# The first attention of a four-layer gated cross-attention kernel, in units of four heads of one batch

## The chip, the cores and the metric

One core of one Trainium2 chip. The metric is the device time of one execution in microseconds (us). The program has one launch and works in float32, in part as sums of a high and a low part (float32r) that TensorE multiplies in one pass.

## What is computed

Eight batches of 128 tokens with 256 columns (`x`), eight contexts of 128 tokens with 128 columns (`ctx`). Four layers, each a cross-attention and a feed-forward part with a gated residual. The change is in the first attention, with 16 heads of 128:

```python
xn = _layernorm(x)
q = (xn @ Wq).reshape(B, Sq, 16, 128);  q = rmsnorm(q, gq)      # eps 1e-5, over the 128 columns of a head
k = (ctx @ Wk).reshape(B, Skv, 16, 128); k = rmsnorm(k, gk)
v = (ctx @ Wv).reshape(B, Skv, 16, 128)
scores = einsum('bqhd,bkhd->bhqk', q, k) * 128**-0.5
attn = softmax(scores, axis=-1)
out = einsum('bhqk,bkhd->bqhd', attn, v).reshape(B, Sq, 2048)
x = x + tanh(g_xattn[0]) * (out @ Wo)
```

Behind it come the first feed-forward part (weights packed in four bits with block scales, 2048 wide), an attention with 16 heads of 16 and a second key set (DCA), an 8-bit product, an attention with 8 key heads and a mask, a feed-forward part of 704, an attention with rotated positions and a mixture of 16 experts.

## The kernel before

The work is written out by hand for five engines (`@block.sync`, `tensor`, `scalar`, `gpsimd`, `vector`), each with its own order, tied by semaphores. There are 16 stages `n`; stage n is layer part `n // 2` on the batches 0 to 3 (n even) or 4 to 7 (n odd), so 512 tokens. PSUM has eight banks of 128 x 512 float32. Values and output weights are multiplied once (`weight_products`, L549), so that a head needs only `ctx` and the product `out_w[0]`.

The first attention is `keys0` and `wide(0)`, `wide(1)` on each engine:

- `keys0` (TensorE L536, ScalarE L1258, VectorE L2055): for a batch and four heads, keys = context times `Wk` (L542, 512 columns) in banks 2 and 3 by turns; ScalarE squares them (L1265) and copies them to `heads` in H (L1266); VectorE sums the squares (L2059). All 16 products of four batches run before the head loop; those of batches 4 to 7 run between the output products of stage 0. `scale_keys0` (L2063) takes the roots with small VectorE operations; VectorE multiplies two heads by them, GpSimd the others (L1662).
- `wide` (TensorE L566, ScalarE L1279, GpSimd L1640, VectorE L2077): loop over 16 heads, a unit being one head of four batches. TensorE projects the queries turned (128 columns of a head x 512 tokens, six matmuls of high and low parts, L616, bank 0), turns the keys (L627, bank 1), adds up squared queries by a product with a matrix of ones (L641, bank 6), makes the scores (L652, banks 2 and 3 by turns), turns the weights three heads later (L667, bank 4) and multiplies by the context (L678, banks 5 and 7 by turns). ScalarE copies and squares the queries (L1310, L1316), copies the turned keys with the scale `gqk` (L1318) and the turned weights (L1325), and takes four exponentials with bias `neg_max` and scale `q_rstd`, which sum their rows (L1333). GpSimd takes the query root (L1677) and divides by the row sums (L1694). VectorE takes the maxima (L2113), multiplies them by the root (L1915), inverts the row sums (L2102) and copies each head's result into `heads` (L2132). Output products (L590) follow after the last heads.
- `unpack` (VectorE, L2041): four operations of 512 columns make a piece of the feed-forward weights, in 16 steps of stage 0 and 8 of stage 1. `moments`, `normalise`, `angles`, `rotations` and `residual` are VectorE's other work in these stages.

Helpers record many operations under one line: L1908 is `tensor_tensor`, L1911 and L1912 `tensor_scalar`, L1915 `scalar_tensor_tensor` on VectorE; L452 is a load on SyncE's queue, in the order in which the loads are written. After stage 1, `ffn(2)` begins; its first matmul (L849) needs split weights: ScalarE makes the high part (L1396, after the outputs of stage 1), GpSimd the low part (L1860).

The order of TensorE in a step i is: project head i; turn keys i; sums and scores of head i - 1; turn weights i - 3; context product i - 4.

## Time and profile before

| | us |
|---|---|
| median of 3 runs | 1146.59 (1146.18 to 1155.82) |
| profiled execution | 1150.55 |
| its span, first to last instruction | 1148.50 |
| first projection of queries / first feed-forward matmul, from the span's start | 40.2 / 308.8 |
| TensorE, VectorE, ScalarE, GpSimd busy in the span | 1039.3, 707.4, 613.4, 353.1 |

All positions in time are counted from the span's start. "Busy" is the time in which an engine has an instruction under way; TensorE's matmuls overlap, so a matmul's own duration is longer than its share of a row of them. The granted clock is TensorE's, as a share of 2.4 GHz.

### The profile page before, as it was taken

To read this page: it belongs to the slowest core of one execution; us is meant where nothing else is said; L and a number is where in the kernel's file an instruction comes from. 1 tells how busy PE (TensorE), PEld (TensorE's weight loads), DVE (VectorE), ACT (ScalarE), POOL (GpSimd) and SP (SyncE) were. 2 spreads that over 40 slices of the span, in tenths; PEclk is the share of its full clock that TensorE was granted. 3 is DMA by queue.
4 is the path that set the end of the run, shared out by engine and by line. 5 is a ranking of instruction groups with operands and counts; after the bars stand their busy time and mean duration, and the time that the engine had idled before them with its cause. 6 is when DMAs were issued, how large, how long until landed. Compare 5 with 4: busy or idle time off the path is not lost.

```text
span 1148.5 us, 18005 instructions
## 1 busy us (share of the span) xinstructions
PE 1039.3 (90%) x6140; PEld 814.6 (71%) x6148; DVE 707.4 (62%) x1508; ACT 613.4 (53%) x1996; POOL 353.1 (31%) x372
## 2 busy tenths in 40 slices
PE   6778898999999899878878999998879998799998
PEld 2677775889787788655567999995545655576775
DVE  4688833776267631256776555655767876865645
ACT  5756654785232211277855555553448998563442
POOL 0555411663265350056322321120122222750000
PEclk9999999999999999989999999999989999899899
DMA  8111100000100000220023000000020000000000
GB/s 310 37 37 48 45 20 0 1 19 25 52 1 1 1 1 1 79 106 1 2 82 144 1 1 2 1 1 27 1 108 1 2 2 2 0 1 1 19 1 19
DMA packets 14152, 34.49 MB, mean 30 GB/s; under 512 B 4080, under 2 KB 7792, under 8 KB 13040
## 3 DMA queue, kind: packets, MB, share of 16 engines
q1 hardware_dynamic: 14064, 33.35, 8.3%
q8 instruction: 51, 0.84, 0.3%
q14 instruction: 37, 0.30, 0.1%
HBM read 32.30 MB, written 1.05 MB: 29 GB/s over the span
## 4 chain that ended last, share of the span: by engine, by line
PE 69%; DVE 18%; ACT 6%; POOL 3%; issue 3%; DMA 1%; DVEq 0%; SPq 0%; ACTq 0%; POOLq 0%
PE bank L849 7%; PE bank L946 6%; PE bank L590 5%; PE bank L747 5%; PE bank L914 5%; PE bank L882 4%; PE bank L1094 4%; PE bank L715 3%; PE bank L1110 3%; PE bank L759 2%; PE bank L725 2%; PE bank L542 2%; PE bank L616 2%; DVE R L1912 2%; PE bank L1133 2%
## 5 line engine op out<-in xcount | busy, mean ns | idle before, releaser
L1566 ACT ACTIVATE S<-bank,n_max 128x128 f32<-128x128 f32 (+1 forms) x320 | 112.7, 437 | 6.3 <-DVE n_max L2527 6.3
L1566 ACT ACTIVATION_READ_ACCUMULATOR S<-bank,n_max 128x1 f32 x320 | 87.0, 281 | 0.0
L1333 ACT ACTIVATE S<-bank,neg_max,q_rstd 128x128 f32<-128x128 f32 x128 | 57.0, 458 | 50.6 <-DVE neg_max L1915 50.6
L2527 DVE TENSOR_REDUCE n_max<-bank 128x4 f32<-128x512 f32 (+1 forms) x96 | 60.0, 654 | 37.4 <-PE bank L1094 36.8
L1714 POOL TENSOR_TENSOR S<-S,row_sum 128x512 f32<-128x512 f32 x32 | 33.3, 1040 | 137.6 <-DVE row_sum L1908 137.6
L1421 ACT ACTIVATE S<-bank 128x512 f32<-128x512 f32 x32 | 19.1, 597 | 99.0 <-PE bank L849 99.0
L1908 DVE TENSOR_TENSOR S<-bank,S 128x512 f32<-128x512 f32 x32 | 22.1, 691 | 76.3 <-PE bank L849 75.0
L1742 POOL TENSOR_TENSOR H<-A,consts 128x448 f32<-128x448 f32 (+1 forms) x32 | 31.7, 994 | 111.8 <-PE bank L1094 75.5
L747 PE MATMUL bank<-A,H 128*128 128x256 f32 x256 | 61.1, 381 | 2.9 <-DVE H L2175 2.9
L882 PE MATMUL bank<-Bw,S 128*128 128x256 f32 x256 | 61.9, 387 | 0.0
L1110 PEld LDWEIGHTS bank<-consts,S 128*128 128x128 f32 (+1 forms) x328 | 36.5, 143 | 34.7 <-issue 21.4
L1378 ACT ACTIVATE S<-bank,neg_max 128x128 f32<-128x128 f32 x128 | 45.2, 365 | 29.6 <-DVE neg_max L1912 29.2
L590 PE MATMUL bank<-A,H 128*128 128x256 f32 x256 | 57.3, 380 | 1.3 <-DVE q_var L1911 1.3
L1094 PE MATMUL bank<-H,X 32*128 32x512 f32 (+1 forms) x192 | 55.2, 640 | 2.6 <-POOL H L1742 2.1
L1908 DVE TENSOR_TENSOR S<-bank,H 128x512 f32<-128x512 f32 (+1 forms) x48 | 33.1, 690 | 39.5 <-PE bank L928 32.0
L1677 POOL TENSOR_TENSOR q_rstd<-q_var,minus_half 128x4 f32<-128x4 f32 x32 | 32.2, 1007 | 80.9 <-DVE q_var L1911 80.9
L882 PEld LDWEIGHTS bank<-Bw,S 128*128 128x128 f32 x256 | 49.1, 194 | 8.4 <-issue 1.4
L590 PEld LDWEIGHTS bank<-A,H 128*128 128x128 f32 x256 | 48.0, 190 | 9.1 <-DVE q_var L1911 1.4
L1110 PE MATMUL bank<-consts,S 128*128 128x128 f32 (+1 forms) x328 | 47.4, 286 | 5.8 <-DVE x_sb L1915 2.7
L747 PEld LDWEIGHTS bank<-A,H 128*128 128x128 f32 x256 | 46.1, 190 | 8.9 <-DVE H L2175 4.0
L1515 ACT ACTIVATE S_r<-S 128x512 fp32r<-128x512 f32 (+1 forms) x48 | 30.3, 632 | 39.9 <-DVE S L1908 39.9
L946 PE MATMUL bank<-S_r,A_r 128*128 128x512 f32 x128 | 49.9, 440 | 0.2 <-DVE S_r L1908 0.2
(357 smaller groups left out, 3015.8 us busy)
## 6 DMA issues: line engine op xcount, KB each, us to landing
Bw<-in_L_wo SPq DMA_DIRECT2D x2, 2048.0 KB, 12.2
Bw<-in_moe_w SPq DMA_DIRECT2D x1, 3072.0 KB, 13.9
A<-in_moe_w SPq DMA_DIRECT2D x1, 2992.0 KB, 10.2
A<-in_L_wq SPq DMA_DIRECT2D x1, 2048.0 KB, 12.3
Bw<-in_L_wqT SPq DMA_DIRECT2D x1, 2048.0 KB, 7.7
x_sb<-in_x SPq DMA_DIRECT2D x2, 512.0 KB, 8.7
A<-in_L_wk SPq DMA_DIRECT2D x1, 1024.0 KB, 7.8
Bw<-in_L_wvT SPq DMA_DIRECT2D x1, 1024.0 KB, 6.1
```

What stands on the lines that cost most here:

```text
L590: mm = nc.tensor.matmul(bank[6 + b // 2][:, (b % 2) * D:(b % 2 + 1) * D], heads[:, h, b * P:(b + 1) * P], out_w[s][:, h, :], start=(h == 0 ...
L747: mm = nc.tensor.matmul(bank[6 + b // 2][:, (b % 2) * D:(b % 2 + 1) * D], L2_heads[j % 4][:, b * P:(b + 1) * P], out_w[4][:, h, :], start= ...
L849: mm = nc.tensor.matmul(bank[2 * which + i % each][:, :], weights[:, f, :], x[:, f, :], start=(f == 0 and q == 0), stop=(f == 1 and q == 2))
L882: mm = nc.tensor.matmul(bank[6 + b // 2][:, (b % 2) * D:(b % 2 + 1) * D], gated[m % 4][0:w, b * P:(b + 1) * P], ff0_down[0:w, m, :], start ...
L914: mm = nc.tensor.matmul(bank[i % 2][0:w, :], weights[:, f, cols], x[:, f, :], start=(f == 0 and q == 0), stop=(f == 1 and q == 2))
L946: mm = nc.tensor.matmul(bank[6 + f][:, :], weights, h, start=(m == 0 and q == 0), stop=(m == size - 1 and q == 2))
L1094: mm = nc.tensor.matmul(dst[:, 0:w], nqT[bt % 2][rows, f * P:(f + 1) * P], kbd[f][rows, 0:w], start=True, stop=True)
L1110: mm = nc.tensor.transpose(bank[na.pt_bank[gi]][0:w, u * P:(u + 1) * P], np_ring[s][na.np_slot[gi]][:, u * w:(u + 1) * w], ident)
L1333: e = nc.scalar.activation(p_ring[h % 4][:, cols], bank[2 + h % 2][:, cols], ACT.Exp, bias=neg_max[:, h, b:b + 1], scale=q_rstd[:, h, b:b ...
L1566: e = nc.scalar.activation(p[:, cols], bank[na.s_bank[gi]][:, cols], ACT.Exp, bias=n_max[:, slot, 4 * j + u:4 * j + u + 1], accum_out=tota ...
L1908: return nc.vector.tensor_tensor(o, a, b, op)
L2527: nc.vector.tensor_reduce(top, sc, AX, ALU.max, negate=True).then_inc(n_nb, 1)
```

## The change

One run of 32 units replaces both stages. Unit i is batch `i // 4` with heads `4 * (i % 4)` to `+ 3`; the four slots of a bank are four heads, no longer four batches. For unit i:

- Keys and queries are both projected with tokens as rows (128 tokens x 512 columns of four heads), keys in bank 0, queries in bank 1. ScalarE squares both, VectorE sums both, GpSimd takes both roots with two operations each, and VectorE multiplies both when it reads the bank. The product with ones is gone, as are the stored keys. The queries have to be turned now: keys and queries are turned through bank 2, one after the other, a unit later.
- The scores have bank 3 alone. The exponentials have no scale operand; VectorE's maximum is negated by the reduction itself.
- The context product is one matmul of 512 columns in bank 5, copied by ScalarE; a unit's output products (four heads) follow a unit later inside the loop.
- The query weights and the tokens of x are split in pieces (a quarter of the weights in each of the first units; x batch by batch). Loads of keys and queries are split so that the first 512 columns come first, and small loads that aren't needed at once go behind the large ones.
- The weight products are made in steps 2 and 3. The 24 pieces of the 4-bit weights are unpacked in steps 5 to 28, each in two halves with other work between. Moments, normalisation and residuals stand at steps 1, 3, 9, 12, 20, 22, 28.
- The feed-forward part's first weights are split, and the sine is taken, before stage 1's outputs are waited for; `rotations` moves into `ffn(2)` at i = 13.

The core of the diff, without the lines removed; those are those of `keys0`, `scale_keys0`, `wide` and `unpack` described above. Tables and loads:

```diff
+        L0_PRODUCTS = {2: range(0, 4), 3: range(4, 8)}
+        L0_X_AT = {6: (1, 0), 7: (1, 1), 24: (2, 0), 26: (2, 1)}
+        L0_X_SPLIT_AT = {0: 1, 1: 2, 2: 3, 10: 4, 14: 5, 18: 6, 22: 7}
+        UNPACK_AT = {i: i - 5 for i in range(5, 29)}
...
+            load(L0_wk[:, 0:512], dram["L0_wk"][:, 0:512], "wk0")
+            wq = dram["L0_wq"].rearrange("p (f n) -> p f n", f=2)
+            load(L0_wq[:, :, 0:512], wq[:, :, 0:512], "wq0")
+            load(gates[:, 0:4], dram["g_xattn"].partition_broadcast(P), "gate")
+            load(gates[:, 4:8], dram["g_ffn"].partition_broadcast(P), "gate")
+            load(gqk[:, 0:1], dram["gq"], "gate")
+            load(gqk[:, 1:2], dram["gk"], "gate")
+            load(L0_wk[:, 512:2048], dram["L0_wk"][:, 512:2048], "wk1")
+            load(L0_wq[:, :, 512:2048], wq[:, :, 512:2048], "wq1")
+            load(Bw[:, 6144:8192], dram["L0_wvT"], "wvo0")
+            load(Bw[:, 8192:12288], dram["L0_wo"], "wvo0")
+            load(x_sb[:, CB:B, :], dram["x"][CB:B].rearrange("b p d -> p b d"), "x1")
             load(qn_col[:, 0:1], dram["qn_w_col"], "rows")
             load(qn_col[:, 1:2], dram["qn_b_col"], "rows")
```

TensorE:

```diff
+            def layer0():
+                for i in range(BOTH + 5):
+                    if i < BOTH:
+                        b, g = divmod(i, 4)
+                        cols = slice(512 * g, 512 * g + 512)
+                        pe.wait_ge(ld["wk1" if i else "wk0"], 16)
+                        if i:
+                            pe.wait_ge(k_scaled, i)
+                        nc.tensor.matmul(bank[0][:, :], ctxT[:, b, :], L0_wk[:, cols], start=True, stop=True)\
+                            .then_inc(k_mm, 1)
...
+                    j = i - 1
+                    if 0 <= j < BOTH:
+                        pe.wait_ge(k_scaled, j + 1)
+                        if j:
+                            pe.wait_ge(qT_cp, j)
...
+                        for m in range(4):
+                            mm = nc.tensor.transpose(bank[2][:, m * P:(m + 1) * P],
+                                                     L0_keys[j % 2][:, m * P:(m + 1) * P], ident)
+                        mm.then_inc(kT_mm, 1)
+                    if i < BOTH:
+                        pe.wait_ge(x0_low, b + 1)
+                        pe.wait_ge(wq_low, min(i, 3) + 1)
+                        if i:
+                            pe.wait_ge(q_scaled, i)
...
+                                mm = nc.tensor.matmul(bank[1][:, :], x, weights,
+                                                      start=(f == 0 and q == 0), stop=(f == 1 and q == 2))
+                        mm.then_inc(q_mm, 1)
+                    j = i - 1
+                    if 0 <= j < BOTH:
+                        pe.wait_ge(q_scaled, j + 1)
+                        pe.wait_ge(kT_cp, j + 1)
+                        for m in range(4):
+                            mm = nc.tensor.transpose(bank[2][:, m * P:(m + 1) * P],
+                                                     L0_queries[j % 2][:, m * P:(m + 1) * P], ident)
+                        mm.then_inc(qT_mm, 1)
+                    if i in L0_PRODUCTS:
+                        products0(L0_PRODUCTS[i])
+                    j = i - 2
+                    if 0 <= j < BOTH:
+                        pe.wait_ge(qT_cp, j + 1)
+                        if j:
+                            pe.wait_ge(ex, j)
+                        for m in range(4):
+                            cols = slice(m * P, (m + 1) * P)
+                            mm = nc.tensor.matmul(bank[3][:, cols], L0_qT[j % 2][:, cols], L0_kT[j % 2][:, cols],
+                                                  start=True, stop=True)
+                        mm.then_inc(s_mm, 1)
...
+                    j = i - 3
+                    if 0 <= j < BOTH:
+                        pe.wait_ge(p_norm, j + 1)
+                        if j:
+                            pe.wait_ge(pt_cp, j)
+                        for m in range(4):
+                            mm = nc.tensor.transpose(bank[4][:, m * P:(m + 1) * P],
+                                                     p_ring[j % 4][:, m * P:(m + 1) * P], ident)
+                        mm.then_inc(pt_mm, 1)
+                    j = i - 4
+                    if 0 <= j < BOTH:
+                        b, g = divmod(j, 4)
+                        pe.wait_ge(ot_cp, j + 1)
+                        if j == 0:
+                            pe.wait_ge(pre_cp, 8)
+                        if b in (4, 6) and g == 0:
+                            pe.wait_ge(resid_done[0], b // 2 - 1)
+                        for m in range(4):
+                            h = 4 * g + m
+                            mm = nc.tensor.matmul(bank[6 + b // 2 % 2][:, (b % 2) * D:(b % 2 + 1) * D],
+                                                  L0_heads[j % 2][:, m * P:(m + 1) * P], out_w[0][:, h, :],
...
+                    if i in L0_X_AT:
+                        pe.wait_ge(qT_cp, i)
+                        transpose_x(*L0_X_AT[i])
+                    j = i - 3
+                    if 0 <= j < BOTH:
+                        pe.wait_ge(pt_cp, j + 1)
+                        if j:
+                            pe.wait_ge(ot_cp, j)
+                        nc.tensor.matmul(bank[5][:, :], ctx_tok[:, j // 4, :], pt_ring[j % 2],
+                                         start=True, stop=True).then_inc(ot_mm, 1)
```

ScalarE:

```diff
+            def layer0():
+                act.wait_ge(ld["gate"], 64)
+                nc.scalar.activation(tg[:, :], gates[:, :], ACT.Tanh).then_inc(tg_ready, 1)
+                for i in range(BOTH + 5):
+                    j = i - 4
+                    if 0 <= j < BOTH:
+                        act.wait_ge(ot_mm, j + 1)
+                        nc.scalar.activation(L0_heads[j % 2], bank[5][:, :], ACT.Copy).then_inc(ot_cp, 1)
+                    if i < BOTH:
+                        act.wait_ge(k_mm, i + 1)
+                        if i:
+                            act.wait_ge(k_red, i)
+                        nc.scalar.activation(L0_squares[0], bank[0][:, :], ACT.Square).then_inc(k_sq, 1)
+                    if i == 0:
+                        high_wq(0)
+                        for f in range(2):
+                            copy_xT(0, f)
+                        high_x0(0)
+                        act.wait_ge(gqk_set, 1)
+                    j = i - 1
+                    if 0 <= j < BOTH:
+                        act.wait_ge(kT_mm, j + 1)
+                        nc.scalar.activation(L0_kT[j % 2], bank[2][:, :], ACT.Copy, scale=gqk[:, 2:3]).then_inc(kT_cp, 1)
+                    if i < BOTH:
+                        act.wait_ge(q_mm, i + 1)
+                        if i:
+                            act.wait_ge(q_red, i)
+                        nc.scalar.activation(L0_squares[1], bank[1][:, :], ACT.Square).then_inc(q_sq, 1)
+                    if i < 3:
+                        high_wq(i + 1)
+                    if i in L0_X_SPLIT_AT:
+                        high_x0(L0_X_SPLIT_AT[i])
+                    j = i - 1
+                    if 0 <= j < BOTH:
+                        act.wait_ge(qT_mm, j + 1)
+                        nc.scalar.activation(L0_qT[j % 2], bank[2][:, :], ACT.Copy).then_inc(qT_cp, 1)
+                    for u in L0_PRODUCTS.get(i, ()):
+                        copy_product(0, u)
+                    j = i - 3
+                    if 0 <= j < BOTH:
+                        act.wait_ge(pt_mm, j + 1)
+                        nc.scalar.activation(pt_ring[j % 2], bank[4][:, :], ACT.Copy).then_inc(pt_cp, 1)
+                    j = i - 2
+                    if 0 <= j < BOTH:
+                        act.wait_ge(nb, j + 1)
+                        for m in range(4):
+                            cols = slice(m * P, (m + 1) * P)
                             e = nc.scalar.activation(
+                                p_ring[j % 4][:, cols], bank[3][:, cols], ACT.Exp,
+                                bias=neg_max[:, slot(j), m:m + 1],
+                                accum_out=row_sum[:, slot(j), m:m + 1])
                         e.then_inc(ex, 1)
+                    if i in L0_X_AT:
...
+                    if i == BOTH:
+                        act.wait_ge(q_mm, BOTH)
+                        high_x(2)
```

GpSimd:

```diff
+                def root(total, red, u):
+                    pool.wait_ge(red, u + 1)
+                    nc.gpsimd.tensor_scalar(total, total, 1.0 / P, 1e-5, ALU.mult, ALU.add).then_inc(g_chain, 1)
+                    chained[0] += 1
+                    pool.wait_ge(g_chain, chained[0])
+                    return nc.gpsimd.tensor_tensor(total, total, minus_half.broadcast_to([P, CB]), ALU.pow)
+                pool.wait_ge(g_chain, 1)
+                low_wq(0)
+                low_x0(0)
+                for i in range(BOTH + 3):
+                    j = i - 3
+                    if 0 <= j < BOTH:
+                        pool.wait_ge(rs, j + 1)
+                        v = p_ring[j % 4].rearrange("p (m k) -> p m k", m=4)
+                        nc.gpsimd.tensor_tensor(v, v, broadcast(row_sum[:, slot(j), :], [P, 4, P]), ALU.mult)\
+                            .then_inc(p_norm, 1)
+                    if i < BOTH:
+                        root(k_ss[:, slot(i), :], k_red, i).then_inc(k_root, 1)
+                        if i < 3:
+                            low_wq(i + 1)
+                        root(q_rstd[:, slot(i), :], q_red, i).then_inc(q_root, 1)
+                    if i in L0_X_SPLIT_AT:
+                        low_x0(L0_X_SPLIT_AT[i])
```

VectorE:

```diff
+                    if i < BOTH:
+                        dve.wait_ge(k_sq, i + 1)
+                        nc.vector.tensor_reduce(k_ss[:, slot(i), :], L0_squares[0].rearrange("p (m d) -> p m d", m=4), AX,
+                                                ALU.add).then_inc(k_red, 1)
...
+                    if piece:
+                        unpack_bits(*piece)
+                    if i < BOTH:
+                        dve.wait_ge(q_sq, i + 1)
+                        nc.vector.tensor_reduce(q_rstd[:, slot(i), :], L0_squares[1].rearrange("p (m d) -> p m d", m=4), AX,
+                                                ALU.add).then_inc(q_red, 1)
+                    j = i - 2
+                    if 0 <= j < BOTH:
+                        top = neg_max[:, slot(j), :]
+                        dve.wait_ge(s_mm, j + 1)
+                        nc.vector.tensor_reduce(top, bank[3][:, :].rearrange("p (m k) -> p m k", m=4), AX,
+                                                ALU.max, negate=True).then_inc(nb, 1)
+                    if i < BOTH:
+                        dve.wait_ge(k_root, i + 1)
+                        tt(L0_keys[i % 2].rearrange("p (m d) -> p m d", m=4),
+                           bank[0][:, :].rearrange("p (m d) -> p m d", m=4),
+                           k_ss[:, slot(i), :].unsqueeze(2).broadcast_to([P, 4, P]), ALU.mult).then_inc(k_scaled, 1)
+                        dve.wait_ge(q_root, i + 1)
+                        tt(L0_queries[i % 2].rearrange("p (m d) -> p m d", m=4),
+                           bank[1][:, :].rearrange("p (m d) -> p m d", m=4),
+                           q_rstd[:, slot(i), :].unsqueeze(2).broadcast_to([P, 4, P]), ALU.mult).then_inc(q_scaled, 1)
+                    if piece:
+                        unpack_scale(*piece)
+                    j = i - 2
+                    if 0 <= j < BOTH:
+                        dve.wait_ge(ex, j + 1)
+                        nc.vector.reciprocal(row_sum[:, slot(j), :], row_sum[:, slot(j), :]).then_inc(rs, 1)
...
+                    if i == 1:
+                        dve.wait_ge(ld["x1"], 16)
+                        moments(1)
+                    if i == 3:
+                        normalise(1)
+                    if i == 9:
                         angles()
+                    if i == 12:
+                        residual(0, 0)
+                    if i == 20:
+                        residual(0, 1)
+                        dve.wait_ge(resid_done[0], 2)
+                        moments(2)
+                    if i == 22:
+                        normalise(2)
+                    if i == 28:
+                        residual(1, 0)
```

## Rows read from the trace of the kernel before

**Rows 1.** Windows: start:end, length, busy us of PE, PEld, DVE, ACT, POOL, granted clock.

```profile
0.00:40.20 40.20, 29.06 (x80) 14.50 (x81) 23.19 (x56) 26.42 (x47) 7.57 (x9) 1.00 0.73 247
40.20:150.80 110.60, 92.63 (x632) 82.15 (x633) 87.56 (x178) 67.31 (x198) 55.08 (x48) 0.98 0.13 39
150.80:203.00 52.20, 47.42 (x193) 33.14 (x192) 19.98 (x37) 23.69 (x43) 7.36 (x5) 0.97 0.00 1
...
203.00:273.90 70.90, 69.20 (x532) 64.48 (x531) 52.91 (x127) 56.91 (x176) 41.89 (x41) 1.00 0.03 9
```

**Rows 2.** Chain of waits, second head loop: start us, us, engine and line.

```profile
261.07 1.38 PE bank L616 x6
266.00 1.38 PE bank L616 x6
...
270.94 0.89 PE bank L641 x8
271.83 0.89 PE bank L652 x8
272.72 0.44 PE bank L667 x4
...
274.05 3.46 PE bank L590 x16
```

**Rows 3.** Chain of waits, first head loop, one head to the next.

```profile
107.20 1.02 POOL q_rstd L1677
...
112.80 1.02 POOL q_rstd L1677
```

**Rows 4.** Chain of waits, end of the attention.

```profile
288.93 17.38 PE bank L590 x80
...
308.80 1.57 PE bank L849 x4
```

**Rows 5.** Timeline of TensorE, two key products: start, duration us.

```profile
174.84 1.88 PE L542 MATMUL bank<-A,ctxT 128*128 128x512 f32 x4
```

**Rows 6.** Timeline: GpSimd's normalisation and VectorE's scaled maximum beside it.

```profile
255.17 1.04 POOL L1694 TENSOR_TENSOR S<-S,row_sum 128x512 f32<-128x512 f32 x1
...
255.57 0.65 DVE L1915 SCALAR_TENSOR_TENSOR neg_max<-neg_max,q_rstd 128x4 f32<-128x4 f32 x1
```

**Rows 7.** Groups by form, VectorE: busy us, mean ns | idle before.

```profile
L1908 DVE TENSOR_TENSOR S<-bank,H 128x512 f32<-128x512 f32 x46 | 31.8, 691 | 38.6 <-PE bank L928 31.2 <-remote 6.5 <-issue 0.9
...
L2059 DVE TENSOR_REDUCE k_ss<-S 128x4 f32<-128x512 f32 x32 | 22.0, 688 | 32.0 <-ACT S L1265 31.9
...
L1908 DVE TENSOR_TENSOR H<-H,k_ss 128x512 f32<-128x512 f32 x4 | 4.3, 1108 | 0.0
```

**Rows 8.** Costliest groups of the page, ScalarE.

```profile
L1333 ACT ACTIVATE S<-bank,neg_max,q_rstd 128x128 f32<-128x128 f32 x128 | 57.0, 458 | 50.6 <-DVE neg_max L1915 50.6
...
L1421 ACT ACTIVATE S<-bank 128x512 f32<-128x512 f32 x32 | 19.1, 597 | 99.0 <-PE bank L849 99.0
...
L1378 ACT ACTIVATE S<-bank,neg_max 128x128 f32<-128x128 f32 x128 | 45.2, 365 | 29.6 <-DVE neg_max L1912 29.2
```

**Rows 9.** Groups by form, GpSimd.

```profile
L1647 POOL TENSOR_TENSOR A_r<-A,Bw_r 128x1024 fp32r<-128x1024 f32 x4 | 10.0, 2491 | 27.2 <-ACT Bw_r L1272 27.2
...
L1749 POOL TENSOR_SCALAR mv<-mv 128x4 f32<-128x4 f32 x4 | 0.8, 194 | 17.0 <-DVE mv L1963 17.0
```

**Rows 10.** Timeline of VectorE at the start.

```profile
7.61 1.41 DVE L1949 BATCH_NORM_STATS2 stats<-x_sb 128x6 f32<-128x256 f32 x4 [6.63 <-DMA x_sb<-in_x]
...
11.85 1.38 DVE L1911 TENSOR_SCALAR xn<-x_sb,mv,x_rstd 128x256 f32<-128x256 f32 x4
```

**Rows 11.** Windows around a pause of TensorE in the first head loop.

```profile
74.00:78.00 4.00, 1.14 (x7) 0.84 (x6) 3.52 (x21) 0.00 (x0) 0.39 (x1) 0.91 0.37 104
78.00:80.00 2.00, 2.00 (x11) 2.00 (x11) 1.45 (x3) 0.33 (x1) 2.00 (x3) 0.50 0.00 0
```

**Rows 12.** Instructions on the tile R: lowest, median, highest ns.

```profile
L1912 DVE TENSOR_SCALAR R<-R x24: 426/1145/2474, 51.0 to 280.2; 128x512 uint32<-128x512 uint32 x24
```

549 lines of the change are left out of this document (123 added, 426 removed).

## Prediction, written before the changed kernel was run

> **What bounds the kernel now.** I read the first attention only (0 to 308.8 us); apart from one small insert everything behind it is unchanged, and starts when its first feed-forward matmul starts. Rows 1 (the windows) cut it in stretches: a start of 40.2 us, the head loop of the first four batches, a passage of 52.2 us, the head loop of the last four, and then the output products up to 308.8. TensorE is busy 92.6 of 110.6 us in the first loop and 69.2 of 70.9 in the second. So the second loop is TensorE's: in the chain of waits one head follows the next by 266.00 - 261.07 = 4.93 us with TensorE pieces alone [rows 2]. The first loop isn't: there the chain goes over GpSimd's root and VectorE, and a head takes 112.80 - 107.20 = 5.60 us [rows 3], because VectorE also unpacks the 4-bit weights. The start and the passage are mostly serial work on keys and output products. At the end, TensorE waits for the first split weights: the output products end at 288.93 + 17.38 = 306.3, the first feed-forward matmul starts at 308.8 [rows 4].
>
> **TensorE's work per unit.** From rows 2: projection of the queries 1.38, eight records of 128 columns 0.89 (the sums with ones and the scores; the product with the context is of the same size), four transposes 0.44, and 16 records of the output product (eight matmuls) 3.46, so 1.73 for four. The key product: four records in 1.88 us, of which about 0.15 is the last one's end, so 0.87 for one product [rows 5]. The context product, now one of 512 columns, is the same 0.87. A unit after (four heads of one batch) is 0.87 keys + 0.44 turned keys + 1.38 queries + 0.44 turned queries + 0.89 scores + 0.44 turned weights + 1.73 output + 0.87 context = 7.06 us. Before, a head, one of the 32 key products and its output products were 4.93 + 0.87 + 1.73 = 7.53 us: gone are the sums with ones (0.89), added the turned queries (0.44). That is 32 x 0.45 = 14 us of work. The rest of the gain must come from waits: keys and output products now stand inside the loop.
>
> **VectorE per unit.** Start from the 5.60 us of a unit with unpacking [rows 3]. Out go a small read of the sums (about 0.15), the scaling of the maxima (0.65 in rows 6) and the copy of the head (0.69, as a bank operation of rows 7). In come two sums of squares at 0.69 and two scalings from a bank. The trace has no scaling from a bank by a broadcast column. Lower bound 0.69, an addition from a bank; upper bound 1.11, the same scaling out of SBUF [rows 7]. I take 0.69: the source is the bank. Then 5.60 - 1.49 + 2.76 = 6.9 us, in which about 0.5 is still the old wait for a root. With 1.11 it is 7.7. 24 of the 32 units have a piece to unpack; the others need 2.6 less. So VectorE lies just under TensorE's 7.06, and TensorE sets the pace.
>
> **ScalarE and GpSimd.** ScalarE was busy 56.9 of 70.9 us [rows 1], 4.0 per head. It gets two more operations of 0.6 (six of 512 columns instead of four) and each exponential loses its scale operand, 0.458 to 0.365 us [rows 8], 0.37 per unit: 4.8 in all, hidden by TensorE, so the cheaper exponentials are priced at nothing. If VectorE set the pace they would still be off the path, but for the wait of the next unit's square. GpSimd: normalisation 1.04, and two roots of 0.19 + 1.02 [rows 3, 6, 9], 3.5 per unit. Here keys and queries each have a single bank: the next query product waits for root and scaling. That loop is 1.38 + 0.35 to the square, 0.6, sum 0.72, root 1.3, scaling 0.8, 5.2 us, under 7.06. Behind TensorE's waiting product stand turned queries and scores, which need it anyway.
>
> **Start.** x is there at 7.6, its normalisation ends at 11.85 + 1.38 = 13.2 [rows 10], as before. Transposes, copies and the split of the first 128 tokens (a quarter of the old work) bring the first query product to 18, against 40.2. But in the first three units GpSimd's split of the next quarter of the query weights (2.49 us [rows 9]) stands ahead of the query root: product 1.7, square 0.6, split on ScalarE 1.0, GpSimd 2.5, root 1.25, scaling 0.8, about 7.9, plus about 1 while the clock is low after the idling. The clock row shows it: after a pause TensorE ran at a granted 0.50, its 1.2 GHz, for two us [rows 11]. So the fourth product is at about 44.8, and with the second half of the weight products (3.6 us) in it the fifth starts at 53.8. The smaller key and query loads come earlier than x needs them; if they didn't, the cover is gone and each us late is a us.
>
> **Sum.** Fifth query product 53.8; 27 units to the last one 190.6; four turned x parts 1.8. VectorE's other work in the loop (moments 4.2 as in rows 10, normalisation 1.4, the angles and three residuals by estimate 4.8 from operations of the same sizes: 10.4 us) comes on an engine with 0.2 to 0.7 us to spare per unit, and TensorE can stand about 1 us of delay: I take 7 us of stall and 2 for the clock, between 0 and 14. From the last query product to the first feed-forward matmul: rest of its unit 4.4, the next 4.8, 3.9, then a wait of 0.8 (score, maximum, exponentials, reciprocal, normalisation), 0.44 + 1.73 + 0.87, the copy 0.7, and GpSimd and ScalarE prepare the weights beside the last output product, 2.2: with 1.4 for the product itself 21.3. In all 53.8 + 190.6 + 1.8 + 9 + 21.3 = 276.5, against 308.8: 32.3 us earlier. What moves behind it: the sine with its table is on ScalarE while TensorE does the first two tiles (5.5 us), and the rotations (some 2 us) are on VectorE in a stretch that has slack. Both nothing; without cover 3 together. The profiled execution took 1150.55 (span 1148.50), so it would be 1118.3; the median of the runs is 3.96 under it, so I predict **1114 us**.
>
> The trace shows what happens when VectorE and GpSimd meet: an operation on four columns took 0.65 us and ended at 256.22, when GpSimd's normalisation (255.17 + 1.04) ended [rows 6]. The unpacking's second operation takes 0.43 at least, 1.15 in the median and 2.47 at most [rows 12]. The Trainium skill ("SBUF — State Buffer", section "SBUF: two separate sides") calls the pair of ports that both share an exclusive lock: a VectorE operation in a two-port mode or with two SBUF inputs, or GpSimd's, holds it for the whole instruction and the other blocks. By that rule, the trace agrees, and it speaks against this change: both scalings read a bank and stay free, but each unit now has three GpSimd operations of 1 us beside the unpacking. That is the first rival.
>
> **Rivals.**
> *VectorE sets the pace.* The first two unpacking operations stand right where the normalisation and the key root run; if one is blocked for the longest case, 2.47 instead of 1.15 [rows 12], the unit is 6.9 + 1.3 = 8.2, less the old wait 7.7 to 8.2. At 8.0 that is 24 x 0.94 = 22.6 us more: 1137. For it: the close race 6.9 to 7.06. Against it: the median 1.15 already contains a blocking, and the 0.5 wait may go.
> *The VectorE-GpSimd round trip makes it slower.* The reciprocal releases the normalisation, behind which the key root, then the query root wait, and both scalings wait on them, the next unit's reciprocal behind these. Normalisation 1.14, key root with its meeting of the unpacking 2.2, query root 1.25, scaling 0.8, second half of the unpacking 1.2, reciprocal 0.2: 6.8, hidden. With the longest blocking (+1.3) and scalings at 1.11 (+0.84) it is 8.9, and the roots hold up all 27 units where it isn't hidden: 27 x 1.85 = 50 us: 1164. It decides from 1.2 us over 7.06, 8.3 us a unit, where the whole gain is gone. Against it: it needs both upper ends at once.
> *The stalls hide.* VectorE's extras disappear in the slack (-9) and the start keeps its clock (-5): 1100. For it: in the second loop of before, with moments, a normalisation and eight pieces in it, TensorE was idle 70.9 - 69.2 = 1.7 us only [rows 1].
>
> **Chances.** Forecast 0.70 (1106 to 1124 alone), VectorE's pace 0.15, round trip 0.06, hidden stalls 0.09. Faster by over 1% means under 1135: forecast, hidden stalls and a third of the second case, 0.85; within 1% (what a measurement of this kernel can tell from no change) 0.09; slower 0.06. Range 1098 to 1138: below the hidden case, above VectorE's pace.
>
> **What would show it.** The query projections follow each other by 7.1 us in units 5 to 31, TensorE busy over 95% there; the chain has TensorE pieces; the sums with ones are gone; scalings of 0.69; exponentials of 0.37. The first query product at 18, the first feed-forward matmul near 276. Wrong: a spacing of 8 with VectorE in the chain, scalings near 1.1, or the start reaching unit 4 after 60.

## The result and the profile after

The changed kernel takes 1112.03 us (median of 4 runs, 1110.50 to 1113.75) beside 1150.89 us of the kernel before (median of 4 runs). The ratio is 0.9662, 95% interval 0.9605 to 0.9719: faster, by 3.4%. The profiled execution took 1110.50 us, span 1108.7. I had predicted 1114 for the median and 1118.3 for the profiled execution. The sum was right in its main term, TensorE's 27 units; three smaller terms erred and mostly cancelled. That the median fell within 2 us is in part luck: the profiled execution came out 7.8 us under its forecast, 6.4 of them behind the attention, and the median of the runs lies 1.5 us above it, where I had put it 4 us below.

In the windows of the changed kernel (columns as in [rows 1]) the stretches are the start to the first query product, the first four units, the units from the fifth query product (57.22) to the last, and the tail to the first feed-forward matmul:

```profile
0.00:20.07 20.07, 5.95 (x19) 3.67 (x19) 8.04 (x26) 5.64 (x9) 3.38 (x8) 1.00 0.92 329
20.07:57.22 37.15, 26.72 (x114) 18.68 (x115) 15.59 (x41) 19.95 (x46) 20.16 (x24) 1.00 0.29 91
57.22:252.00 194.78, 192.73 (x1047) 150.92 (x1046) 149.65 (x300) 135.04 (x388) 103.27 (x140) 1.00 0.10 29
252.00:275.43 23.43, 19.89 (x106) 15.27 (x105) 6.55 (x12) 14.93 (x44) 7.99 (x10) 1.00 0.14 46
```

TensorE is busy 192.73 of 194.78 us in the long stretch, 99%; VectorE 149.65 (77%), ScalarE 69%, GpSimd 53%. The passage between the two head loops [rows 1] has gone. The chain of waits of one unit shows the same, TensorE pieces alone (start us, us, what):

```profile
64.50 1.39 PE bank L618 x6
65.89 0.44 PE bank L626 x4
66.33 0.89 PE bank L638 x8
67.22 0.44 PE bank L647 x4
67.66 1.73 PE bank L660 x8
69.39 0.86 PE bank L674 x2
70.25 0.86 PE bank L589 x2
71.11 0.44 PE bank L604 x4
71.54 0.46 PE bank L618 x2
```

Query projection, turned queries, scores, turned weights, output, context, keys, turned keys, and the next projection after 7.04 us. The head of [rows 2] has its sums with ones (L641) in their place, which are missing here, and its keys and output products stood outside the loop. The groups of VectorE, ScalarE and GpSimd from 57 to 252 us (busy us, mean ns, idle before):

```profile
L1862 DVE TENSOR_TENSOR H<-bank,q_rstd 128x512 f32<-128x512 f32 x27 | 18.7, 691 | 5.3 <-POOL q_rstd L1633 5.1
L2026 DVE TENSOR_REDUCE q_rstd<-S 128x4 f32<-128x512 f32 x27 | 18.5, 686 | 10.1 <-ACT S L1286 9.7
L1866 DVE TENSOR_SCALAR R<-R 128x512 uint32<-128x512 uint32 x24 | 10.3, 427 | 0.8
...
L1306 ACT ACTIVATE S<-bank,neg_max 128x128 f32<-128x128 f32 x108 | 38.1, 371 | 5.2 <-DVE neg_max L2032 5.2
...
L1633 POOL TENSOR_TENSOR k_ss<-k_ss,minus_half 128x4 f32<-128x4 f32 x27 | 31.6, 1170 | 2.3
L1643 POOL TENSOR_TENSOR S<-S,row_sum 128x512 f32<-128x512 f32 x28 | 29.3, 1047 | 55.6 <-DVE row_sum L2048 55.6
```

Scalings from a bank cost 0.69 us (the lower bound I took, [rows 7]), exponentials 0.371 (0.458 in [rows 8]). The second unpacking operation (L1866) has fallen from 1.145 us in the median [rows 12] to 0.427.

Up to the first feed-forward matmul TensorE was busy 270.70 of 308.80 us before and is busy 245.30 of 275.43 us now: of the 33.4 us gained there, 25.4 are less busy time (my count of removed work had 14; busy time also holds overlapping and slow instructions, and I did not take the rest apart), 8.0 less idle time. From that matmul to the end of the span it was 839.7 us and is 833.3: another 6.4 us that my prediction had no term for. Of the 33.4 us, 20.1 are gained up to the first query projection (40.2 to 20.07 us) and 13.2 from there on (268.6 to 255.4 us). These shares are read from the windows; the experiments below test what limits the new loop and its two ends, but none puts back the 16 key products in front or the sums with ones as they were.

### The profile page after: what moved, and what is told of

It is laid out like the page before. It is cut to its first block, busy times and chain, and to the rows that moved or that the text cites. A ratio compares the mean times of both kernels' runs of the same rounds, so it can differ in the third digit from the quotient of the medians.

```text
span 1108.7 us, 17399 instructions
## 1 busy us (share of the span) xinstructions
PE 1008.2 (91%) x5820; PEld 775.7 (70%) x5828; DVE 695.7 (63%) x1479; ACT 609.1 (55%) x2001; POOL 373.7 (34%) x446
## 4 chain that ended last, share of the span: by engine, by line
PE 74%; DVE 13%; ACT 6%; POOL 3%; issue 2%; DMA 1%; DVEq 0%; SPq 0%; ACTq 0%; POOLq 0%
PE bank L834 8%; PE bank L931 6%; PE bank L732 5%; PE bank L899 5%; PE bank L867 4%; PE bank L660 4%; PE bank L618 4%; PE bank L1079 4%; PE bank L700 3%; PE bank L1095 3%; PE bank L744 2%; PE bank L638 2%; PE bank L710 2%; PE bank L589 2%; PE bank L674 2%
## 5 line engine op out<-in xcount | busy, mean ns | idle before, releaser
L1668 POOL TENSOR_TENSOR S<-S,row_sum 128x512 f32<-128x512 f32 x32 | 33.3, 1041 | 136.3 <-DVE row_sum L1862 136.3
L732 PE MATMUL bank<-A,H 128*128 128x256 f32 x256 | 61.1, 381 | 2.9 <-DVE H L2096 2.9
L660 PE MATMUL bank<-A,H 128*128 128x256 f32 x256 | 60.7, 380 | 0.7 <-ACT H L1266 0.7
L1643 POOL TENSOR_TENSOR S<-S,row_sum 128x512 f32<-128x512 f32 x32 | 34.4, 1075 | 65.0 <-DVE row_sum L2048 65.0
L1478 ACT ACTIVATE H<-bank 128x512 f32<-128x512 f32 (+1 forms) x48 | 28.6, 596 | 38.8 <-PE bank L899 38.8
```

What stands on the lines that cost most here:

```text
L660: mm = nc.tensor.matmul(bank[6 + b // 2 % 2][:, (b % 2) * D:(b % 2 + 1) * D], L0_heads[j % 2][:, m * P:(m + 1) * P], out_w[0][:, h, :], st ...
L732: mm = nc.tensor.matmul(bank[6 + b // 2][:, (b % 2) * D:(b % 2 + 1) * D], L2_heads[j % 4][:, b * P:(b + 1) * P], out_w[4][:, h, :], start= ...
```

## The experiments

All start from the changed kernel. e2_two_more_vector, e3_four_more_vector, e4_unpack_together, e5_scores_twice, e6_split_ahead and e12_gpsimd_as_before were timed in one execution each, so their readings rest on stretches of the profile and not on the time. The table gives, in us of each profiled execution, the first, fifth and last query projection, the first feed-forward matmul, the span, what lies between the last two, and the granted clock over the whole span.

| kernel | 1st | 5th | 32nd | feed-forward | span | rest | clock |
|---|---|---|---|---|---|---|---|
| before | | | | 308.80 | 1148.5 | 839.7 | 0.971 |
| changed | 20.07 | 57.22 | 251.61 | 275.43 | 1108.7 | 833.3 | 0.979 |
| c_after (changed, again) | 20.21 | 57.82 | 252.13 | 275.93 | 1114.3 | 838.4 | 0.968 |
| e1_root_in_exp | 20.17 | 53.18 | 248.14 | 272.68 | 1107.7 | 835.0 | 0.978 |
| e2_two_more_vector | 19.85 | 62.71 | 269.15 | 295.69 | 1130.3 | 834.6 | 0.975 |
| e3_four_more_vector | 19.97 | 67.04 | 318.13 | 350.70 | 1188.3 | 837.6 | 0.963 |
| e4_unpack_together | 19.86 | 58.17 | 254.89 | 278.69 | 1124.8 | 846.1 | 0.960 |
| e5_scores_twice | 18.28 | 57.65 | 274.47 | 300.80 | 1134.3 | 833.5 | 0.978 |
| e6_split_ahead | 19.57 | 54.08 | 248.51 | 272.33 | 1107.3 | 835.0 | 0.978 |
| e8_both | 18.06 | 51.63 | 246.05 | 269.87 | 1115.7 | 845.8 | 0.964 |
| e9_gate_first | 19.87 | 57.47 | 251.90 | 277.92 | 1115.3 | 837.4 | 0.973 |
| e10_start_and_moments | 17.57 | 50.83 | 242.69 | 266.49 | 1102.4 | 835.9 | 0.976 |
| e11_all | 17.75 | 51.03 | 243.39 | 267.92 | 1103.1 | 835.2 | 0.979 |
| e12_gpsimd_as_before | 20.36 | 59.76 | 259.97 | 283.78 | 1120.8 | 837.0 | 0.970 |

### Does the form of the scaling matter?

```
-    tt(L0_queries[i % 2], bank[1], q_rstd[...], ALU.mult)
+    nc.vector.tensor_copy(L0_queries[i % 2], bank[1][:, :])
+    tt(top, top, q_rstd[:, slot(j), :], ALU.mult)      # behind the maximum
-    ACT.Exp, bias=neg_max[...]
+    ACT.Exp, bias=neg_max[...], scale=q_rstd[...]
```

> The changed kernel with the title's edit undone alone: VectorE copies the queries unscaled out of the bank, the root goes to the maxima (one more small VectorE operation per unit) and back into the exponentials as their scale operand. Theory (TensorE alone sets the pace of the loop, other engines have 1.5 us to spare per unit): query products still follow each other by 7.0 to 7.1 us, exponentials cost 0.46 instead of 0.37 us, and the time stays within 4 us of the changed kernel's 1112. Rival (the form of the scaling is what gained, through ScalarE or the maxima): each unit is longer by 0.4 to 1.0 us, 13 to 32 us in all, so 1125 to 1144.

The "title's edit" of this text is the scaling of the queries when VectorE reads the bank, with the exponentials freed of their scale operand. Without it the kernel takes 1110.36 us (4 runs), ratio to before 0.9639 (0.9558 to 0.9720); the changed kernel's 0.9662 lies inside. The exponentials cost 0.453 us again, 8 us more of ScalarE's time, and the spacing stays 7.04. So this edit gains nothing in the loop. It costs about 4 us in the first four units (fifth product at 53.18, not 57.22), where TensorE isn't the bound and the queries' scaling waits for its root; 1.3 of them come back later (0.6 in the loop, 0.7 in the tail, where the extra small operation stands in the chain).

### Does TensorE set the pace?

```
+    for _ in range(2):      # the score matmuls, each issued twice
         mm = nc.tensor.matmul(bank[3][:, cols], L0_qT[j % 2][:, cols], L0_kT[j % 2][:, cols], ...)
```

> The changed kernel with the four score matmuls of each unit issued twice: only TensorE gets work, 0.4 to 0.9 us per unit (the old sums with ones in another place). Theory (TensorE bound): the spacing of the query products grows by exactly what the four records cost, 32 of them, 14 to 28 us in all, 1126 to 1140. Rival (another engine sets the pace and TensorE waits): less than half of that shows.

1136.06 us (one run). The spacing is 7.93, exactly 7.04 + 0.89. The first feed-forward matmul is 25.4 us later: 28.5 by 32 such steps, less 1.8 from an earlier start (below) and 1.2 from a shorter stall at unit 20. TensorE it is.

### How much room has VectorE?

```
+    for _ in range(2):      # 4 in the second kernel
+        link(nc.vector.tensor_reduce(top, bank[3], AX, ALU.max, negate=True))
     nc.vector.tensor_reduce(top, bank[3], AX, ALU.max, negate=True).then_inc(nb, 1)
```

> The changed kernel with the maximum of a bank taken three times in each of the 32 units: two more VectorE operations of about 0.69 us, 1.4 us per unit, standing right ahead of the real maximum. Theory (VectorE is busy 5.5 of 7.04 us in the mean, 77%): the loop without stalls stays at 7.04 to 7.3 us per unit; the time rises by 0 to 8 us, to at most 1120. Rival (VectorE or the round trip with GpSimd was within 0.2 us of the pace, as my sum of 6.9 us had it): 24 units x 1.2 us, 29 us more, about 1141.

> The same with four more maxima, 2.8 us per unit. Theory: 5.5 + 2.8 = 8.3 us of VectorE where there is a piece to unpack (24 units), above 7.04, so VectorE takes the pace there: a spacing of 8.2 to 8.8 us in those units and 7.04 in the 8 without; 24 x 1.2 to 1.8, 29 to 43 us more: 1141 to 1155. Rival (VectorE already at 6.9): 9.7 us per unit, 64 us more, about 1176.

Two more: spacing 7.17, as expected, but 1132.12 us, well over my 1120. Four more: 8.62 in nearly all units, those without a piece to unpack too, and 1190.11 us. So VectorE's sum of busy time, as my theory had it, can't be what binds in those units. The chain of waits of the kernel with four more, from one key product to the next in a unit without a piece, names a round:

```profile
299.60 1.10 PE bank L589 x2
300.70 0.44 PE bank L604 x4
301.13 1.40 PE bank L618 x6
...
302.56 0.60 ACT S L1286
...
303.19 0.69 DVE q_rstd L2026
...
303.89 0.70 DVE neg_max L2033
...
306.79 0.69 DVE neg_max L2035
307.48 0.61 DVE H L1862
...
308.22 0.67 PE bank L589
```

Keys, turned keys, query projection, their square (ScalarE), the sum of squares, the maxima, the key scaling, and only then the next key product, since keys and queries have one bank each. The roots are beside it. It takes 8.62 with four more maxima and 7.17 with two; two cost 1.45, so without any it would be 5.7 us, an estimate by a straight line. That is the hidden limit: 1.3 us under TensorE's 7.04.

In the units with a piece the chain takes another way round, which has the unpacking in it. From the same kernel, a unit earlier:

```profile
290.72 1.05 ACT S L1306 x6
291.77 0.49 ACT H L1266
292.26 0.49 ACT S L1271
...
292.78 0.69 DVE k_ss L2016
293.47 0.65 DVE R L1865
...
294.13 0.43 DVE R L1866
...
294.64 0.69 DVE q_rstd L2026
```

Sum of the queries' squares, maxima, exponentials, ScalarE's copy of the last context product and its square of the keys, their sum, two unpacking operations, and the queries' sum again. The two rounds share VectorE from the queries' sum to the last maximum and tie: in the kernel with two more this one too takes 7.16 us (162.32 less 155.16), and it ends 0.04 us after the query's square that closes the other (162.25 and 162.21). There VectorE itself is nearly full, busy 6.84 of 7.17 us and, with four more, 8.22 of 8.62; in the units without a piece it is busy 6.2 of 8.62, and the spacing is the same. In the first four units, around the angles (unit 10) and the moments (unit 20) and in the tail nothing is to spare, and there the two more maxima cost in full: 5.7 us up to the fifth product, 8.5 at the steps around those units, 3.5 by the 0.13 of spacing, 2.7 in the tail.

### Why was VectorE cheaper than I summed?

```
-    unpack_bits(*piece) ... (behind the scalings) unpack_scale(*piece)
+    unpack_bits(*piece); unpack_scale(*piece)     # both ahead of the queries' sum of squares
```

> The changed kernel with the two halves of a piece's unpacking (bits, then scale) one behind the other at the place of the first half, ahead of the queries' squares. Theory (who starts first holds the ports; where the unpacking now stands it rarely meets GpSimd, and VectorE's round has 1.3 us to spare): the spacing of the query products in the 24 units with a piece grows from 7.04 to at most 7.4 us, 0 to 9 us in all, because 1.15 us of unpacking moves into the round from the query projection over square, sum, maximum and both scalings back to the next key product; VectorE's busy time per unit changes by under 0.5 us. Rival (VectorE is cheaper than I summed only because of that placement): its busy time rises by 1.2 us or more per unit and the spacing goes to 8, 23 us more.

The spacing stays 7.04 and no operation's mean changes by more than 0.03 us; only the units with other VectorE work stall longer (11.45, 8.44, 10.12 and 7.38 us), 3.3 us to the first feed-forward matmul. So it isn't the place of the unpacking. (The time, 1126.56, is 16.1 us above the changed kernel's profiled execution; 12.8 of them lie behind the marker, at a lower granted clock, see below.)

```
+    pool.wait_ge(k_red, i + 1)
+    nc.gpsimd.tensor_tensor(R[:, 4096:4608]..., ctx_tok[:, 0:4, :], minus_half..., ALU.mult)   # 128 x 512, result unused
     root(k_ss[:, slot(i), :], k_red, i).then_inc(k_root, 1)
```

> The changed kernel with one multiplication of 128 x 512 more on GpSimd in every unit, into unused columns, where the key scaling of the kernel before was released: when VectorE has summed the keys' squares. Theory (VectorE was cheaper than I summed because the change took that GpSimd operation away, which held the ports against the unpacking): the second operation of the unpacking rises from 0.43 to 0.9 to 1.2 us again in the mean, or the GpSimd operation itself from 1.04 to 1.9 where VectorE came first; the round grows by 1.1 to 1.9 us, from 5.8 to at most 7.7, so the spacing is 7.04 to 7.7 us. Rival (the blocking had another cause): both operations keep their times, 0.43 and 1.04 us.

That gives it. In this kernel's groups (57 to 252 us; 1122.61 us in one run) the second unpacking operation (L1869 there) is at its old time, to the nanosecond of the old median [rows 12]:

```profile
L1869 DVE TENSOR_SCALAR R<-R 128x512 uint32<-128x512 uint32 x24 | 27.5, 1145 | 0.8
...
L1647 POOL TENSOR_TENSOR R<-ctx_tok,minus_half 128x512 f32<-128x512 f32 x26 | 30.6, 1175 | 13.3 <-DVE k_ss L2019 13.0
```

VectorE's busy time from 57 to 252 us goes from 149.9 to 168.3 us (86%), and still most steps are 7.04; the cost (8.4 us at the feed-forward matmul) falls where no room is: 12.30 us at unit 20, 8.84 after the angles. The kernel before had such an operation on GpSimd, the key scaling, and its own trace agrees: each of the 14 unpacking operations of 1.14 to 1.15 us that met it began 0.43 us after a key scaling of 1.29 us, and the seven that met no GpSimd operation took 0.427. The change moved the key scaling to VectorE, where it reads a bank. I had counted its arrival there and forgotten what its departure frees.

### The start

```
+    if i < 3:                       # ScalarE, now ahead of the wait for the query product
+        high_wq(i + 1)
     act.wait_ge(q_mm, i + 1)
```

> The changed kernel, in its first three units: ScalarE rounds the next quarter of the query weights before it waits for the unit's query projection, so GpSimd's split of that quarter (2.35 us) runs beside the projection and no longer stands ahead of the root of the queries. Theory (that split is on the path in the first three units): the second and third query products come 2 us earlier each, the fourth 0 to 2 (VectorE's moments of the second half stand there), the loop is as before; the first feed-forward matmul is 3 to 6 us earlier than 275.4, the time 1106 to 1109. Rival (the split was hidden, or its 2.35 us now block VectorE's squares by the shared ports): within 1 us of 1112.

```
+    pool.wait_ge(ln_done[0], 1)     # second edit, GpSimd
     low_wq(0)
```

> As the run with the split ahead, and GpSimd starts its first split only when VectorE has normalised the first four batches. Theory (that split, started 0.35 us after VectorE's four operations, held them up from 1.38 to 3.48 us, and they are on the path to the first query product): the four take 1.38 to 1.45 us, the first query product starts 1.5 to 2.5 us earlier than 20.07, and the time is 1103 to 1107. Rival (the first product waits for the first split of weights itself, which now comes later): no gain from this part, 1106 to 1109.

The first edit: the first two steps take 7.55 and 6.67 for 9.09 and 7.77, the third stays (10.51 for 10.49), the feed-forward matmul is at 272.33, 3.1 us earlier, and the one run took 1109.05 us. The second: the four operations take 1.38 us and the first product starts at 18.06, both as expected; the feed-forward matmul is at 269.87. The changed kernel's timeline shows what it mends, four normalising operations and GpSimd's split beside them:

```profile
12.52 3.48 DVE L1865 TENSOR_SCALAR xn<-x_sb,mv,x_rstd 128x256 f32<-128x256 f32 x4
...
12.87 2.34 POOL L1617 TENSOR_TENSOR A_r<-A,H_r 128x1024 fp32r<-128x1024 f32 x1 [12.05 <-ACT H_r L1248]
```

The kernel with the scores twice ran the same code there, but its split came later: ScalarE, which rounds the weights first, waited for the small load of `gk` until 12.53 us, where the changed kernel has it at 11.06.

```profile
12.83 1.38 DVE L1866 TENSOR_SCALAR xn<-x_sb,mv,x_rstd 128x256 f32<-128x256 f32 x4
...
14.32 2.35 POOL L1618 TENSOR_TENSOR A_r<-A,H_r 128x1024 fp32r<-128x1024 f32 x1 [13.50 <-ACT H_r L1249]
```

1.38 us when alone (as before, [rows 10]), 3.48 when GpSimd comes in between. Counted from the first of these operations, the first query product follows after 7.55 us in the changed kernel and after 5.45 in e8_both and in this one. The median of e8_both, though, was 1113.11 us, no better than the changed kernel and over my 1103 to 1107: its four executions took 1106.51, 1108.74, 1117.48 and 1117.85, at a granted clock of 0.978, 0.976, 0.964 and 0.964. The program was the same in all.

### The clock behind the attention

> The changed kernel once more, unchanged, beside the two below. Theory (behind the attention the granted clock falls for longer or shorter from execution to execution, 48 to 83 us in all in the profiles so far, at about 0.37 us of time per us): its executions scatter over about 10 us, 1108 to 1120, while the profiled one has its fifth query product at 57 and its first feed-forward matmul at 275 to 276 whatever the clock does later. Rival (the clock windows belong to a kernel, not to an execution): all executions within 3 us of 1112.

1113.72 us (6 runs, 1111.08 to 1116.13): a scatter of 5 us, half of what I expected, and more than the rival's. The ends have a granted clock of 0.979 and 0.968; those between don't follow it strictly. Windows of the changed kernel's first profile and then of e8_both, the same stretch of time in both:

```profile
810.00:820.00 10.00, 6.70 (x26) 2.76 (x25) 8.27 (x13) 7.77 (x35) 4.70 (x3) 0.83 0.69 269
820.00:830.00 10.00, 9.22 (x65) 5.42 (x64) 8.41 (x20) 7.85 (x40) 2.25 (x4) 0.65 0.10 40
830.00:840.00 10.00, 9.95 (x99) 6.20 (x98) 6.57 (x13) 10.00 (x54) 3.94 (x4) 1.00 0.01 2
```

```profile
810.00:820.00 10.00, 10.00 (x26) 4.56 (x25) 3.81 (x6) 6.27 (x26) 1.74 (x2) 0.50 0.34 111
820.00:830.00 10.00, 5.59 (x20) 3.37 (x20) 8.40 (x18) 5.91 (x31) 4.20 (x4) 0.50 0.46 198
830.00:840.00 10.00, 10.00 (x80) 5.70 (x78) 6.26 (x13) 6.99 (x37) 4.99 (x5) 0.65 0.00 0
```

In the 10 us ahead of it TensorE was busy 7.3 us in both. The granted clock is 0.5, 1.2 GHz, for 0.17 x 20 + 0.35 x 20 = 10 us in the first and for 10 + 10 + 7 = 27 us in the second. A mean clock of 0.964 is 0.036 x 2 x 1115.7 = 80 us at 1.2 GHz, one of 0.979 is 47: 34 us more, for 12.5 us more in the column "rest", 0.37 us each. The profile of before has 67 us, of which some 7 lie in the attention [rows 1, 11], so 60 behind it against 47: 13 x 0.37 = 4.9 of the 6.4 us, by this estimate. The other profiles go the same way if one counts only the time at half clock that lies behind the marker: 46 us with a rest of 833.3 to 834.6 (changed, e5, e2), 47 to 50 us with 835 (e11, e1, e6), 53 with 835.9 (e10), 57 to 60 with 837.0 to 837.6 (e9, e3, e12), 64 with 838.4 (c_after), 81 with 845.8 and 846.1 (e8, e4). That is an association, not an experiment: what decides whether the clock falls there stays open.

### The end

```
+    stage_before(act, y_ready, 2)   # back ahead of high_weights(0), (1) and the sine
```

> The changed kernel with one part undone: ScalarE again waits for the output of the first attention before it rounds the first weights of the feed-forward stage. Theory (as in the kernel before, that preparation is then on the path): the first feed-forward matmul waits 2.2 to 2.8 us more, the time is 2 to 3 us longer, 1114 to 1115.5, and TensorE's clock falls after the pause as it did in the kernel before, for 3 us more at half rate: up to 1117. Rival (the end of the attention is set by the output products alone): no difference.

1116.49 us (4 runs, 1115.44 to 1117.06). TensorE waits 2.40 us for the first weights where the changed kernel waits 0.20, so the early preparation is worth 2.2 us at this place. From the marker at 277.9 to 300 us the granted clock stayed at 1.00, so that half of the theory is wrong. The rest of its profile, 837.4 us, goes with its clock like the others. Yet one of its other executions, at a granted clock of 0.979, took 1115.44 us, where the changed kernel took 1110.50 and 1111.08 at the same clock. Of that one there is no trace, and where the 2 to 3 us beyond the 2.2 lie stays open.

### A version that beats both

The moments of the second half and of the next stage in pieces, at units 4, 5 and 21, 22, in place of one piece behind units 1 and 20, with both edits of the start; the turns of x come two or three units later to fit:

```
+    if i in (4, 5, 21, 22):         # statistics of two batches, 0.9 us
+        ...
+    if i in (7, 8, 24, 25):         # normalise two batches, 0.7 us
+        centre_rows(n, (2 * half, 2 * half + 1))
-    if i == 1: ... moments(1)
-    if i == 3: normalise(1)
-    ... moments(2)                  # in i == 20
-    if i == 22: normalise(2)
...
+    if i in (6, 23):                # their root, on GpSimd
+        nc.gpsimd.tensor_tensor(dst, dst, minus_half.broadcast_to([P, CB]), ALU.pow)
```

> As the run with both edits of the start, and the moments of the second half and of the next stage's input, which stood in one piece at the end of units 1 and 20, are cut in pieces of 0.7 to 0.9 us over later units, their roots on GpSimd, and the x turns two to three units later. Theory (VectorE's 4.2 us in one piece exceed the 1.3 us that the round through the single query bank has to spare; a piece of 0.9 us doesn't): the third to fourth product of the queries follow by 7 instead of 10.5 us, the units around 20 by 7.04 instead of 9.15; the first feed-forward matmul 5 to 6 us earlier than 269.9, at 264 to 265; time 1098 to 1109 with the clock's scatter. Rival (the spare time is used up, or the delay moves to the fifth unit, where it then stands): 268 or later.

> The last kernel, and besides the queries go unscaled and the root into the exponentials, as in the first run. Theory (only in the first four units, where TensorE does not set the pace, does the queries' scaling wait for the root): the fifth query product another 1 to 3 us earlier, the spacing 7.04 as before, first feed-forward matmul at 262 to 264. Rival (with the split ahead the root is no longer late): the same as the last kernel within 0.5 us, or 0.5 later through one more VectorE operation in the round.

e10_start_and_moments takes 1105.08 us (6 runs, 1101.50 to 1111.09), ratio to before 0.9597 (0.9556 to 0.9637); the changed kernel beside it (c_after) has 0.9667 (0.9628 to 0.9706), and only one of the six executions of each reaches into the other's span. Its attention is 9.4 us shorter, and its long stretch has no gap left:

```profile
50.83:242.69 191.86, 191.86 (x1046) 150.77 (x1044) 150.77 (x297) 134.33 (x387) 105.74 (x144) 1.00 0.10 30
```

The step at unit 20 is 7.03 for 9.15, as expected. The third to fourth product is 9.26 for 10.50 only: I had put 3.5 us of that step down to the moments, but most of them are the first half of the weight products, TensorE's own work. So 266.49, not 264 to 265. e11_all gains nothing more (1106.86, feed-forward matmul at 267.92): with the split out of the way the root is no longer late, and the extra operation costs 0.5 us in the loop and 0.7 in the tail. Its rival was nearer.

## Why the prediction was right, point by point

**What bounds.** Right in the mechanism, and shown: TensorE's unit of 7.06 us is 7.04 by the chain, with work doubled on TensorE alone it grows by that work, and with ScalarE cheaper or dearer by 0.37 us a unit nothing moves.

**The start: 18 and 53.8, measured 20.07 and 57.22.** 2.1 us are the first product. The step that failed is "its normalisation ends at 11.85 + 1.38 = 13.2, as before": it began at 12.52, since x landed 0.7 us later, and GpSimd's first split, which started at 28.0 us before, is now beside it, so that 1.38 became 3.48. What follows took 4.1 us and not the 4.8 that I had left for it. I weighed the port rule against the loop and not against the start, where a GpSimd operation had been moved. The three steps with the split took 27.35 us for my 26.8, but that is luck: they are 9.09, 7.77 and 10.49, where I had three times 7.9 and about 1 for the clock. The slow rate shows in the first step alone, where the six matmuls of the projection start 0.43 us apart and not 0.23 as later, at a granted clock of 1.00 in the rows all the same; and the third step is long by the first half of the weight products, which no term of mine had. Taking the split off the path left it at 10.51. The fourth took 9.80 for 9.0.

**The stalls: 7, and 2 for the clock; measured 2.5 and nothing.** From the fifth to the last query product I had 201.4 us and it was 194.39: 27 x 7.04, the turned x at 1.8, then 0.4 after the angles and 2.1 after the moments. The failed step is VectorE's 6.9 us a unit with "0.2 to 0.7 us to spare": the round has 1.3 to spare and VectorE is busy 5.4 in the mean, because the blocked 1.145 us of unpacking went back to 0.43 when the key scaling left GpSimd, and the 0.5 of the old wait went too. Normalisations, residuals and all but 0.4 us of the angles vanish in that room; only the moments, 4.2 us in one piece, don't. My 5.2 us for the loop through the single query bank were near the 5.7, but it closes over the maxima and the key scaling and not over the root.

**The tail: 21.3, measured 23.8.** I took 0.8 us for the wait ahead of the last turned weights; it was 1.74, since the last normalisation on GpSimd took 1.95 us and not 1.04. VectorE had started the split of the next stage's x (1.21 us) just before it, as the timeline shows:

```profile
267.15 1.21 DVE L1862 TENSOR_TENSOR T_r<-T,X_r 128x1024 fp32r<-128x1024 f32 x1
...
267.31 1.95 POOL L1643 TENSOR_TENSOR S<-S,row_sum 128x512 f32<-128x512 f32 x1 [3.03 <-DVE row_sum L2048]
```

A wait of 0.92 for the last turned keys was in no term of mine either: keys and queries share the bank of their turns, and with no projection left nothing stands in between.

**Downstream: nothing; measured 6.4 us less.** Behind the attention the profile of before had about 60 us at 1.2 GHz and that of after 47. The step "both nothing" is silent on the clock; no run tests the moved sine and rotations by themselves. With the start's 3.4 us too little, the stalls' 7.0 too much and the tail's 2.5 too little, the attention came out 1.1 us under 276.5; these 6.4 us and the place of the median, 5.5 us the other way, make the rest. Beside the later median of before, 1150.89, the gain is 38.9 us where I had 32.6.

**The rivals.** VectorE's pace: refuted, the spacing is 7.04, and two more VectorE operations add only 0.13. The round trip with GpSimd: refuted; neither of the two rounds that bind next goes over GpSimd. Hidden stalls: the nearest to the truth in its own point (stalls 2.5 of 9), and start and tail took back 5.9 of what it saved.

## What to carry to other kernels

Find the round that binds next, not the engine's busy sum: two kernels with two and four more cheap operations gave it in one step (5.7 us under 7.04), and told where such an operation is free (mid loop) and where it costs in full (start, tail, behind a serial piece). When an operation leaves GpSimd for VectorE, count what its departure unblocks, and look at each GpSimd operation that the change puts beside VectorE work on the path. Cut serial side work to pieces below the room of the round; and compare times up to a marker of the code, since the clock behind it can hide 6 us of gain or lend as much.

## What the runs showed of the hardware that I had not expected

Which of VectorE and GpSimd pays for a meeting depends on who starts first, and the price is most of what is left of the other's operation, in both directions: VectorE's four operations 1.38 to 3.48 us, its unpacking 0.43 to 1.145 with one start 0.28 us after GpSimd's; GpSimd's normalisation 1.04 to 1.95 when VectorE started 0.16 us ahead. The Trainium skill ("SBUF — State Buffer", section "SBUF: two separate sides") says that of a GpSimd operation and a VectorE operation in a two-port mode or with two SBUF inputs, whichever starts first has the shared pair of ports for its whole instruction while the other blocks; by that rule, the trace agrees in these three. GpSimd's root on four columns is an exception, and there the measurement decides. In e4_unpack_together the third unpacking operation starts 0.36 us into the root, 24 times, and keeps its 0.43 us:

```profile
132.48 1.19 POOL L1633 TENSOR_TENSOR k_ss<-k_ss,minus_half 128x4 f32<-128x4 f32 x1
...
132.84 0.43 DVE L1865 TENSOR_SCALAR R<-R 128x512 f32<-128x512 f32 x1
```

The root pays itself: 1.17 us in the mean for the keys' root, which meets the unpacking, against 1.007 for the queries'; in e12_gpsimd_as_before, where the keys' root comes later, it is 1.007 too.

One program gave 1106.5 and 1117.9 us on one chip, at a mean granted clock of 0.978 and 0.964; in the profiled execution of 1117.5 us the clock is low in a stretch far behind the change.
